# A tenth field moved from gathers to one-hot lookups in the last two pairs, with padded tables, 16-bit ids and per-pair dense inputs

### What does this kernel compute?

```python
combined = jnp.concatenate([dense_output[:, None, :], embeddings], axis=1)   # 2048 x 27 x 128
interactions = jnp.einsum('bfd,bgd->bfg', combined, combined)
iu, ju = jnp.triu_indices(F, k=1)
z = jnp.concatenate([dense_output, interactions[:, iu, ju]], axis=1)
h = jnp.concatenate([z, r_dense_output], axis=1)                             # 2048 x 607
h = jnp.maximum(h @ W_top1 + b_top1, 0.0)                                    # 512
h = jnp.maximum(h @ W_top2 + b_top2, 0.0)                                    # 256
y = h @ W_top3
```

### What does the change do?

Field 11, with 1250 rows, becomes a tenth lookup in pairs 6 and 7 only; there the gathers go from 17 to 16 a tile. In the other pairs it is still gathered. All looked-up tables are padded to a multiple of 128 rows, so a table has 128 partitions rather than 125 and comes in one DMA rather than two; the number of matmuls of a lookup stays. The ids for the lookups are stored with 16 bits instead of 32. The dense input is no longer loaded whole (1 MB) but by pairs, into two buffers: one for the features, one for the first layer. In the first step VectorE makes the first two one-hot matrices of pair 1 before it copies Gram blocks, and TensorE does those two lookups between the Gram products of the two tiles of pair 0. The first Gram products now wait for the tenth table's split too. The loops over pairs run out their last steps unrolled.

```diff
+EXTRA_FIELD = 11
+TABLE_FIELDS = ONEHOT_FIELDS + (EXTRA_FIELD,)
+TABLE_ROWS = (1250, 1000, 1000) * 3 + (1250,)
+GATHER_FIELDS = tuple(f for f in range(FIELDS) if f not in TABLE_FIELDS) + (EXTRA_FIELD,)
+FIRST_EXTRA = PAIRS - 2
-KROWS = 125
+KROWS = 128
-KTS = tuple(n // KROWS for n in TABLE_ROWS)
+KTS = tuple(-(-n // KROWS) for n in TABLE_ROWS)
+EARLY = 2
+def is_extra(s):
+    return isinstance(s, int) and s >= FIRST_EXTRA
+def lookups(s):
+    return K1H + is_extra(s)
+def lookups_before(s):
+    return (K1H + 1) * s - FIRST_EXTRA if is_extra(s) else K1H * s
+def groups(s):
+    return NGRP - is_extra(s)
...
-        ids = sbuf("ids", [128, K1H * PAIR], i32)
+        ids = sbuf("ids", [128, NTABLES * PAIR], i16)
-        dense = sbuf("dense", [128, BATCH], f32)
+        dense_feature = sbuf("dense_feature", [128, PAIR], f32)
+        dense = sbuf("dense", [128, PAIR], f32)
...
# sync
-                for begin, end in ((0, EVEN_ROWS), (EVEN_ROWS, KROWS)):
-                    sp.dma_start(table_raw[k][begin:end, :, :], table[begin:end, :, :]).then_inc(table_loaded[k], 16)
+                sp.dma_start(table_raw[k], tables[TABLE_FIELDS[k]].rearrange("(p t) d -> p t d", t=KTS[k])
+                             ).then_inc(table_loaded[k], 16)
-            sp.dma_start(dense[:, :], dense_t).then_inc(dense_loaded, 16)
...
# gpsimd
-                for g in range(NGRP):
+                for g in range(groups(tile // 2)):
...
# vector
-                between = 1 if first else ONEHOT_SLOTS
                 copy_blocks(s, 0, first)
                 if not last:
-                    for k in range(between):
+                    for k in range(EARLY if first else 0, ONEHOT_SLOTS):
                         make_onehot(s + 1, k, False)
...
-                    for k in range(between, K1H):
+                    for k in range(ONEHOT_SLOTS, lookups(s + 1)):
                         make_onehot(s + 1, k, False)
...
+            split_table(K1H)
+            for k in range(EARLY):
+                make_onehot(1, k, False)
             over_pairs(dve, step)
...
# tensor
+                if first and u == 0:
+                    pe.wait_ge(table_split, parts_split(K1H))
...
-                late = NGRP - 1 if last else NGRP
+                late = groups(s) - last if not first else TBANKS
                 transpose_rows(s, 1, range(2, late))
                 if not first:
                     layer2(s - 1, 1)
-                transpose_rows(s, 1, range(late, NGRP))
+                else:
+                    for k in range(EARLY):
+                        look_up(1, k, False)
+                transpose_rows(s, 1, range(late, groups(s)))
...
-                fill_features(s + 1, False)
+                fill_features(s + 1, False, EARLY if first else 0)
...
# host
+    for k, f in enumerate(TABLE_FIELDS):
+        rows = np.zeros((KROWS * KTS[k], D), np.float32)
+        rows[:TABLE_ROWS[k]] = arrays[f"tbl_{f}"]
+        arrays[f"tbl_{f}"] = rows
```

More of the change, by code:

```diff
@@ L26 @@
 ONEHOT_FIELDS = (1, 2, 16, 4, 17, 18, 9, 24, 25)
-TABLE_ROWS = (1250, 1000, 1000) * 3
-GATHER_FIELDS = tuple(f for f in range(FIELDS) if f not in ONEHOT_FIELDS)
+EXTRA_FIELD = 11
+TABLE_FIELDS = ONEHOT_FIELDS + (EXTRA_FIELD,)
+TABLE_ROWS = (1250, 1000, 1000) * 3 + (1250,)
+GATHER_FIELDS = tuple(f for f in range(FIELDS) if f not in TABLE_FIELDS) + (EXTRA_FIELD,)
 K1H, NGATHER = len(ONEHOT_FIELDS), len(GATHER_FIELDS)
+NTABLES = len(TABLE_FIELDS)
 FEATURES = FIELDS + 1
@@ L39 @@
 NGRP = len(GROUP_AT) - 1
-KROWS = 125
-EVEN_ROWS = KROWS // 16 * 16
-KTS = tuple(n // KROWS for n in TABLE_ROWS)
+KROWS = 128
+KTS = tuple(-(-n // KROWS) for n in TABLE_ROWS)
 KT_OF = sorted(set(KTS))
@@ L46 @@
 ONEHOT_SLOTS = 3
-ID_PARTS = ((0, 1), (1, 3), (3, 6), (6, 9))
+ID_PARTS = ((0, 1), (1, 3), (3, 6), (6, 10))
 RAW_SLOTS = 5
+EARLY = 2
 NEIGHBOURS = FEATURES - 1
@@ L71, with groups_before @@
 POOL_SHIFTS = 4
+def is_extra(s):
[6 more added lines that the diff above has]
+    return NGRP - is_extra(s)
+def groups_before(s, u):
+    return (NGRP - 1) * (2 * s + u) + 2 * FIRST_EXTRA if is_extra(s) else NGRP * (2 * s + u)
 def build(nc, ids_gather, ids_onehot, dense_t, tables, identity, row_index,
           w_pairs, w_dense, b1, w2, b2, w3, y_out):
-    f32, f32r, i32 = mybir.dt.float32, mybir.dt.float32r, mybir.dt.int32
+    f32, f32r, i32, i16 = mybir.dt.float32, mybir.dt.float32r, mybir.dt.int32, mybir.dt.int16
     ALU, ACT = mybir.AluOpType, mybir.ActivationFunctionType
@@ L92, in build @@
         z = sbuf("z", [128, RTILES, 2, J, GROUPS], f32)
-        dense = sbuf("dense", [128, BATCH], f32)
-        table_hi = [sbuf(f"table_hi{k}", [128, KTS[k], D], f32r) for k in range(K1H)]
-        table_lo = [sbuf(f"table_lo{k}", [128, KTS[k], D], f32r) for k in range(K1H)]
+        dense_feature = sbuf("dense_feature", [128, PAIR], f32)
+        dense = sbuf("dense", [128, PAIR], f32)
+        table_hi = [sbuf(f"table_hi{k}", [128, KTS[k], D], f32r) for k in range(NTABLES)]
+        table_lo = [sbuf(f"table_lo{k}", [128, KTS[k], D], f32r) for k in range(NTABLES)]
         onehot = [sbuf(f"onehot{i}", [128, KTS[i], PAIR], f32r) for i in range(ONEHOT_SLOTS)]
-        ids = sbuf("ids", [128, K1H * PAIR], i32)
+        ids = sbuf("ids", [128, NTABLES * PAIR], i16)
         row_idx = sbuf("row_idx", [128, sum(KT_OF)], i32)
@@ L115, in build @@
             "p (i t d) -> p i t d", i=RAW_SLOTS, t=KT_MAX)
-        table_raw = [raw_places[0:KROWS, k % RAW_SLOTS, 0:KTS[k], :] for k in range(K1H)]
+        table_raw = [raw_places[0:KROWS, k % RAW_SLOTS, 0:KTS[k], :] for k in range(NTABLES)]
         t_bank = [ctx.enter_context(nc.psum_tensor(f"t_bank{i}", [128, GRP, TILE], f32)) for i in range(TBANKS)]
@@ L139, in build @@
         STAGED_KT = 512 // D
-        part_at = [(k, begin) for k in range(K1H) for begin in range(0, KTS[k], STAGED_KT)]
+        part_at = [(k, begin) for k in range(NTABLES) for begin in range(0, KTS[k], STAGED_KT)]
         def parts_of(k):
@@ L160, in build @@
         ident_loaded = sem("ident_loaded")
+        dense_feature_loaded = sem("dense_feature_loaded")
         dense_loaded = sem("dense_loaded")
-        table_loaded = [sem(f"table_loaded{k}") for k in range(K1H)]
+        table_loaded = [sem(f"table_loaded{k}") for k in range(NTABLES)]
         w1z_loaded = sem("w1z_loaded")
@@ L196, in over_pairs @@
             step(0, True, False)
-            with eng.Fori(1, PAIRS - 1) as s:
+            with eng.Fori(1, FIRST_EXTRA - 1) as s:
                 step(s, False, False)
+            for pair in range(FIRST_EXTRA - 1, PAIRS - 1):
+                step(pair, False, False)
             step(PAIRS - 1, False, True)
@@ L240, in load_table, with load_dense_feature, load_dense @@
                     sp.wait_ge(table_split, parts_split(k - RAW_SLOTS))
-                table = tables[ONEHOT_FIELDS[k]].rearrange("(p t) d -> p t d", t=KTS[k])
-                for begin, end in ((0, EVEN_ROWS), (EVEN_ROWS, KROWS)):
-                    sp.dma_start(table_raw[k][begin:end, :, :], table[begin:end, :, :]).then_inc(table_loaded[k], 16)
+                sp.dma_start(table_raw[k], tables[TABLE_FIELDS[k]].rearrange("(p t) d -> p t d", t=KTS[k])
+                             ).then_inc(table_loaded[k], 16)
+            def load_dense_feature(pair):
+                sp.dma_start(dense_feature[:, :], dense_t[:, bass.ds(pair * PAIR, PAIR)]
+                             ).then_inc(dense_feature_loaded, 16)
+            def load_dense(pair):
+                sp.dma_start(dense[:, :], dense_t[:, bass.ds(pair * PAIR, PAIR)]).then_inc(dense_loaded, 16)
             for k in range(RAW_SLOTS):
                 load_table(k)
+                if k == 0:
+                    sp.dma_start(ident[:, :], identity).then_inc(ident_loaded, 16)
                 if k == 1:
@@ L250, in _ @@
                     load_ids(0, k // 2 + 1)
-            sp.dma_start(ident[:, :], identity).then_inc(ident_loaded, 16)
-            for k in range(RAW_SLOTS, K1H):
+            load_dense_feature(0)
+            for k in range(RAW_SLOTS, NTABLES):
                 load_table(k)
-            sp.dma_start(dense[:, :], dense_t).then_inc(dense_loaded, 16)
-            sp.wait_ge(onehot_made, K1H)
-            load_all_ids(1)
+                if k == K1H - 1:
+                    for part in range(2):
+                        sp.wait_ge(onehot_made, ID_PARTS[part][1])
+                        load_ids(1, part)
+            for part in range(2, len(ids_loaded)):
+                sp.wait_ge(onehot_made, min(ID_PARTS[part][1], K1H))
+                load_ids(1, part)
+            sp.wait_ge(dense_placed, 1)
+            load_dense_feature(1)
             sp.dma_start(w1z[0:ZROWS, :, :], w_pairs).then_inc(w1z_loaded, 16)
@@ L271, in step @@
                 y_begin, y_made = value((s - 1) * PAIR), value(s)
-                onehots, next_ids = value(K1H * (s + 2)), value(s + 2)
+                layers, pair = value(M1 * s), value(s)
```

(94 more changed lines are left out.)

### Where does the old version spend its time?

How to read it: one execution, slowest core, us unless ns; L and a number is a source line. 1 busy time by engine, 2 the same in 40 slices (tenths; PEclk the granted TensorE clock), 3 DMA queues, 4 the chain that set the end, 5 groups by cost and what they waited for, 6 DMA issues and landing times.

```text
span 366.3 us, 9964 instructions
## 1 busy us (share of the span) xinstructions
PE 338.0 (92%) x4022; PEld 315.0 (86%) x4022; DVE 240.6 (66%) x240; ACT 183.8 (50%) x382; POOL 260.1 (71%) x280
## 2 busy tenths in 40 slices
PE   0567879999999999999999999999999999999897
PEld 0566768998899988998899988998899988998786
DVE  7689768957679284947679284947679284953130
ACT  1766874344634545344644545344644544444453
POOL 5777777777777777777777777777777777777320
PEclk9989999999999999999999999999999999999999
DMA  7999693243132522343132512343132522312210
GB/s 157 245 246 249 193 336 92 70 112 127 53 94 60 180 50 62 89 128 108 51 92 58 180 50 63 89 119 117 51 92 57 180 50 57 93 50 58 52 25 0
DMA packets 19256, 38.76 MB, mean 106 GB/s; under 512 B 6767, under 2 KB 9281, under 8 KB 19110
## 3 DMA queue, kind: packets, MB, share of 16 engines
q1 hardware_dynamic: 10406, 20.64, 20.1%
q0 software_dynamic: 8832, 17.88, 18.5%
HBM read 35.36 MB, written 0.01 MB: 97 GB/s over the span
## 4 chain that ended last, share of the span: by engine, by line
POOL 50%; issue 17%; PE 16%; DMA 8%; DVE 6%; ACT 3%; SPq 1%
POOL rows L317 50%; PE x_bank L540 6%; DMA blocks<-tbl 6%; PE g_bank L579 4%; DVE onehot L350 4%; DVE table_lo L340 2%; DMA rows<-tbl,index 1%; PE t_bank L626 1%; PE x_bank L626 1%; ACT features L426 1%; PE t_bank L554 1%; PE g_bank L611 1%; PE x_bank L611 1%; ACT table_hi L407 1%; ACT blocks L438 0%
## 5 line engine op out<-in xcount | busy, mean ns | idle before, releaser
L317 POOL DMA_INDIRECT rows<-tbl,index x272 | 257.5, 947 | 84.9 <-issue 81.4
L350 DVE TENSOR_TENSOR onehot<-ids,row_number 125x2048 fp32r<-125x2048 int32 (+1 forms) x72 | 172.8, 2459 | 14.5 <-PE x_bank L540 14.2
L540 PE MATMUL x_bank<-onehot,table_hi 125*128 125x256 f32 x624 | 158.4, 293 | 21.3 <-DVE table_lo L340 15.4
L540 PE MATMUL x_bank<-onehot,table_lo 125*128 125x256 f32 x624 | 154.4, 287 | 0.0
L540 PEld LDWEIGHTS x_bank<-onehot,table_hi 125*128 125x128 f32 x624 | 121.7, 195 | 25.6 <-issue 23.8
L540 PEld LDWEIGHTS x_bank<-onehot,table_lo 125*128 125x128 f32 x624 | 122.0, 196 | 0.0
L473 ACT ACTIVATE features<-x_bank 128x256 f32<-128x256 f32 x72 | 45.4, 631 | 88.3 <-PE x_bank L540 86.5
L364 DVE COPY blocks<-g_bank 26x208 f32<-26x208 f32 x128 | 46.6, 364 | 61.1 <-PE g_bank L579 43.5
L579 PEld LDWEIGHTS g_bank<-features 128*58 128x58 f32 x2048 | 57.7, 133 | 10.1 <-issue 4.3
L579 PE MATMUL g_bank<-features 128*58 128x52 f32 x2048 | 61.3, 217 | 3.5 <-ACT features L426 1.7
L438 ACT ACTIVATE blocks<-g_bank 26x208 f32<-26x208 f32 x128 | 43.2, 337 | 22.8 <-PE g_bank L579 18.8
(11 more groups left out here) (34 smaller groups left out, 76.7 us busy)
## 6 DMA issues: line engine op xcount, KB each, us to landing
ids<-ids_onehot SPq DMA_DIRECT2D x16, 384.0 KB, 4.8
rows<-tbl,index POOLq DMA_INDIRECT x272, 2.5
blocks<-tbl SPq DMA_DIRECT2D x6, 448.0 KB
ids<-ids_onehot SPq DMA_DIRECT2D x8, 256.0 KB, 4.1
blocks<-tbl SPq DMA_DIRECT2D x3, 560.0 KB
ids<-ids_onehot SPq DMA_DIRECT2D x8, 128.0 KB, 3.2
dense<-dense_t SPq DMA_DIRECT2D x1, 1024.0 KB, 15.2
w1z<-w_pairs SPq DMA_DIRECT2D x1, 768.0 KB, 8.2
```

The lines of the kernel that those rows point to most:

```text
L317: pool.indirect_dma_start(out=rows[u][:, n, :], out_offset=None, in_=tables[GATHER_FIELDS[n]], in_offset=bass.IndirectOffsetOnAxis(ap=inde ...
L350: dve.tensor_tensor(onehot[k % ONEHOT_SLOTS][0:KROWS, :, :], ids[0:KROWS, PAIR * k:PAIR * (k + 1)].unsqueeze(1).broadcast_to([KROWS, KTS[k ...
L540: last_mm = pe.matmul(x_bank[k % 2][:, 0:PAIR], table[0:KROWS, kt, :], onehot[k % ONEHOT_SLOTS][0:KROWS, kt, :], start=kt + part == 0, sto ...
```

### What were the times without the change?

| what | value |
|---|---|
| time, median of 3 | 368.07 us (367.96 to 368.5) |
| profiled execution: time / span | 368.09 us / 366.3 us |
| TensorE matmul busy | 338.0 us, 92% of the span |
| GpSimd busy | 260.1 us, 71%; 272 gathers, with about 0.3 us of issue after each |
| VectorE busy | 240.6 us, 66% |
| ScalarE busy | 183.8 us, 50% |
| chain that ended last | GpSimd 50%, issue 17%, TensorE 16%, DMA 8%, VectorE 6% |
| DMA in slices 2 to 4 of the span (each 1/40) | 245, 246, 249 GB/s on the page's row for slices of 9.2 us |

### What was predicted before the run?

GpSimd and TensorE were both taken as nearly full, with TensorE hardly leading near the end. 4.4 us more TensorE work plus 0.5 us waits, less 1.8 us and the start's 2 us, gave +1.1 us: 369.2 us, range 365.3 to 371.4.

### Faster or slower?

Slower: a run takes 1.2% more time than it did.

The changed kernel takes 372.45 us (median of 4, 372.23 to 372.9), the kernel before 368.23 us on the same chip: a ratio of 1.0118, 95% interval 1.0106 to 1.0131. It is slower by 1.2%. The prediction named 369.2 us and 365.3 to 371.4: the direction was right, and the time lies above the range.

What follows compares the result with a forecast made beforehand.

Steps and rivals of the forecast that it cites:

- The sum: Whole span: 3.1 us left for the start to pay, less 2 us net gain there, giving +1.1 us, 369.2 us.
- the price of the lookups: TensorE, last two pairs: 4.8 us of matmuls less about 0.45 us of transposes, plus 0.5 us of estimated waits.
- the waits for gathers that it let TensorE win back: TensorE's waits for gathered rows, matmuls 1.0 us and weight loads 0.8 us: at most 1.8 us gained from gathers landing earlier.
- the start: Beginning of the kernel: 16-bit ids and early lookups gain, extra VectorE work and later Gram products cost; 2 us net gain, estimated.
- The two early lookups: Start of the kernel: they fill part of TensorE's waits for one-hots, which are 1.8 us.
- The strongest way to the other side: Start gives TensorE 5 us or more, gathers set the end again: about 365.5 us; chance of faster 0.33.

### Why was the prediction right in direction and too low in size?

The main cause: TensorE, full before the change, was given a tenth lookup in each of the last two pairs, and each made the way from one pair's Gram products to the next 3.1 us longer (26.75 to 29.90 and to 29.88 us), while the four gathers taken from GpSimd, 5.0 us of its time, gave about 1 us (366.28 us against 367.3, both without the tenth lookups). With the swap alone undone the kernel took 367.3 us where the kernel before took 367.5; with the swap in one pair instead of two, 369.85.

The prediction said that TensorE's work and not the gathers would set the end. That held. With the gathers taken away and no lookup put in their place (field 11's rows are then left out in pairs 6 and 7) the kernel became 1 us faster, where GpSimd was relieved of 5. With the lookups added and all gathers kept, TensorE waited for no gathered row at all, and the stretch with the four gathers became 0.4 us longer, the price of four transposes.

The sum was +1.1 us and the measured difference of the spans 4.4 us. What failed are the sizes of its three terms, all too kind: the price of the lookups by 1.4 us, the waits for gathers that it let TensorE win back by 1.2 us, the start by 0.6 us.

- **The lookups.** I took 2 x 2.42 us of matmuls less 0.45 us for transposes, and 0.5 us of waits: 4.9 us. They cost 3.15 + 3.13 = 6.3 us. The 2.42 was right (2.41 in the trace). What was small is the waiting, 0.8 us a lookup and not 0.25. TensorE waited 0.42 us for ScalarE to copy the tenth lookup out of the bank that the next product needs (0.85 us from the start of the last transposes to that product, against 0.43 without the tenth lookup); the product and what followed it to the Gram products were 0.1 us longer; and 0.25 us went into one-hots that came late. Against the kernel with 16 gathers and no tenth lookup, where the transposes are the same on both sides, the two lookups alone cost 6.4 us (29.90 - 26.69 and 29.88 - 26.69).
- **The waits for gathers.** I let TensorE win back 1.8 us of waits in the last two pairs. It won back 0.75 + 0.81 us, and lost 0.93 us to a new wait in pair 5: a net of 0.6 us. This is the step that failed in kind: the gathers are thinned in pairs 6 and 7 alone, but TensorE, which now began earlier, caught up with them in pair 5, where nothing had been thinned. The 1.8 was misread as well. It adds the matmuls' 1.0 us and the weight loads' 0.8 us, which are partly the same pause, as the two lines below from pair 7 of the kernel before show; that 1.56 us came back is near it by luck.

```profile
343.70 0.66 PE L554 MATMUL t_bank<-ident,rows 128*128 128x128 f32 x4 [0.55 <-DMA rows<-tbl,index]
...
343.69 0.42 PEld L554 LDWEIGHTS t_bank<-ident,rows 128*128 128x128 f32 x4 [0.79 <-DMA rows<-tbl,index]
```

- **The start.** I counted 2 us. It gave 1.39 us at pair 1's first Gram products, 1.28 at pair 5's. The last lookup of pair 0 was done 3.6 us earlier (its last transpose began at 41.98 us, not 45.58). But then TensorE stood for 3.1 us until ScalarE, busy with the tenth table, had placed the last features, and 1.1 us for VectorE, busy with the early one-hots, to copy the first Gram blocks. The two early lookups, which were to fill TensorE's waits, gave nothing: pair 0 took 4.84 us longer from tile to tile (12.22 and not 7.38 us) and the way from there to pair 1 only 4.39 us less (23.79 and not 28.18 us), as the waits for one-hots gave way to one of 1.5 us for ScalarE's copy of an early lookup. And the 1.39 us is the gain of one execution at full clock: in the profiles of the three variants with this start in which the clock fell after the 3 us pause, pair 1's first Gram products began at 82.06, 82.57 and 84.12 us, against 82.72 before the change.

The strongest way to the other side, a start that gives 5 us or more so that the gathers set the end at 365.5 us, was far off: the start gave 1.4 us.

The padding to 128 rows cost TensorE nothing: the weight loads of a lookup take 193 ns on average and took 195 with 125 rows. The Trainium skill, TensorE: Matmul & The Clock Gate, section LDWEIGHTS (loading the stationary operand), says that a weight load goes by its columns and not by the rows of the contraction. The two averages agree with it, though 125 and 128 rows are too near each other to show it.

### What carries over to other kernels?

When two engines are both full, moving work from one to the other pays only in the stretch where the one that it is taken from ends last; look for the wait on that engine in that stretch, and take its length as the upper bound of the gain. Here the bound was under a microsecond a pair for work of three. Price the work moved in by the distance between two marks on the receiving engine, not by its matmuls: here a tenth lookup ended in the very bank that the next product writes, so that its copy, which did not matter for the ninth, was waited for. Whether another order of the banks would save that wait was not tried.

### What did the runs show of the hardware?

In the first 36 us the DMA engines moved more in the same busy time: from 9 to 18 us 367 GB/s at a DMA share of 1.02, where the kernel before moved 245 GB/s at 1.06, and from 27 to 36 us the share was down to 0.44 from 1.05. Three things were changed at once there (tables of 128 partitions in one DMA, 16-bit ids, no whole dense load), and which of them did it was not tried. VectorE gained nothing from 16-bit ids: its one-hots for 1250 rows took 2818 ns on average with either, and those for 1000 rows 2281 ns, against 2279 ns with 32-bit ids.

Kernels with the same start met the clock differently. TensorE paused for about 3 us before pair 0's first Gram products in all five profiles with the changed start. After it the granted clock stayed at 1.00 of full speed, 2.4 GHz, in two of them, the changed kernel among them (a pause of 3.08 us), and fell to the lower level, 1.2 GHz, for some microseconds in the other three. That of the kernel with lookups and all gathers (a pause of 2.98 us) read 0.63 and 0.52 in the next two stretches of 4 us, and its next mark came 2.8 us later than the changed kernel's, 2.4 us of it lost after the pause.

What becomes of such a loss depends on the waits behind it. The kernel with lookups and all gathers was still 2.3 us behind at its end (373.0 against 370.7 us). For the kernel without the swap, which waits for gathers later, no such loss can be read from its times: two executions at a mean clock of 1.00 took 367.3 and 367.64 us, eight at 0.995 between 367.17 and 368.0 us.
